# Gated delta rule: load queue reordered, and the decay-argument operand made by ScalarE instead of GpSimd

### What does this kernel compute?

```python
g = jnp.log(jnp.clip(tg * rho, 1e-06))          # log decay of each step
def step(S, inp):
    q_t, k_t, v_t, b_g, b_beta = inp
    S = S * jnp.exp(b_g)[..., None, None]
    kv = jnp.einsum('mbhk,mbhkv->mbhv', k_t, S)
    dv = (v_t[None] - kv) * b_beta[..., None]
    S = S + k_t[..., :, None] * dv[..., None, :]
    o_t = jnp.einsum('mbhk,mbhkv->mbhv', q_t, S)
    return (S, o_t)
_, ys = jax.lax.scan(step, S0, (qt, kt, vt, gt, bt))
o = jnp.einsum('tmbhv,hm->bthv', ys, mode_w)
o = o * gate
return o.reshape(B, T, H * DV) @ Wo
```

### What was edited?

The sync queue's order within a group changes: M's bounce through DRAM comes first; the second half of v, the gate and Wo of the group itself follow, where before those of the next group were loaded at the end; D's bounce comes last. The operand gm is made by ScalarE in four activations, each a copy with a per-partition scale read through a pointer, in place of one GpSimd multiplication. `masks` stands directly ahead of `decays` in ScalarE's iteration. GpSimd also clears `wo` once at the start.

```diff
                 g = h * B + i
                 ends = h == H - 1 if isinstance(h, int) else False
-                nh, ni = h + (i + 3) // B, (i + 3) % B
-                vh_h, vh_i = h + (i + 1) // B, (i + 1) % B
                 bounce_m(g + 1, par)
-                rotation_for(g + 3, nh, ni, 0, skip=ends and i >= 1)
+                rotation_for(g + 2, h + (i + 2) // B, (i + 2) % B, 1, skip=ends and i >= 2)
+                hold(rd, g * (CB - 1))
+                load_v(h, i, 1)
+                hold(ogd, g + 1)
+                load_gate(h, i)
+                hold(yp, g + 1)
+                load_wo(h)
+                rotation_for(g + 3, h + (i + 3) // B, (i + 3) % B, 0, skip=ends and i >= 1)
                 if not (ends and i == B - 1):
                     hold(rd, g * (CB - 1) + CB // 2 - 1)
-                    load_v(vh_h, vh_i, 0)
+                    load_v(h + (i + 1) // B, (i + 1) % B, 0)
                 bounce_d(g + 1, False)
-                rotation_for(g + 3, nh, ni, 1, skip=ends and i >= 1)
-                if not (ends and i == B - 1):
-                    hold(rd, g * (CB - 1) + CB - 1)
-                    load_v(vh_h, vh_i, 1)
-                    hold(ogd, g + 2)
-                    load_gate(vh_h, vh_i)
-                    hold(yp, g + 2)
-                    load_wo(vh_h)
...
+            def masks(e):
+
+                if not (isinstance(e, int) and e <= 0):
+                    stand(act, argd, e, act_stood)
+                for i in range(U):
+                    last = A(gm[:, i, :], s.c("upto"), ACT.Copy, scale=s.logdec[:, bass.ds(e, 1), i:i + 1].rearrange("p o u -> p (o u)"))
+                last.then_inc(gmd, 1)
...
+                masks(n + LAG + 1)
                 decays(n + LAG + 1)
...
-            def masks(e):
-
-                before(pool, argd, e)
-                TTT(gm[:, :, :], per_unit(s.c("upto")), scalars(s.logdec, e), ALU.mult).then_inc(gmd, 1)
...
-                masks(e + 1)
...
+            G.memset(wo[:, :], 0.0)
```

More of the change, by code:

```diff
@@ L876, in _ @@
                 load_rotation(0, 0, part, True)
[L877 to L882, removed]
+            load_v(0, 0, 0)
+            rotation_for(1, 0, 1, 0)
             bounce_m(0, None)
+            rotation_for(1, 0, 1, 1)
             rotation_for(2, 0, 2, 0)
             bounce_d(0, True)
-            rotation_for(2, 0, 2, 1)
             with sp.Fori(0, H - 1) as h:
```

### What did one profiled run look like?

The page is one execution under the profiler, slowest core; times in us unless marked ns, Lnnn a source line. Parts: engine busy times, 40 slices in busy tenths (PEclk is TensorE's granted clock), DMA queues, the critical chain, the costliest instruction groups (busy, mean ns, idle before and its releaser), DMA issues. The chain is left out here.

```text
span 3299.9 us, 115209 instructions
## 1 busy us (share of the span) xinstructions
PE 2533.4 (77%) x42835; PEld 2123.3 (64%) x42835; DVE 1800.7 (55%) x4528; ACT 1107.7 (34%) x3771; POOL 1610.7 (49%) x1718
## 2 busy tenths in 40 slices
PE   4834788888888888888888888888622389889997
PEld 3313778777777777777777787787511268755554
DVE  5632556555555565665665565665666546633333
ACT  2732333333333333333333333333221246522222
POOL 0208767666666676676776676676500025400000
PEclk7965999999999999999999999999856699989999
DMA  1383332342242233233233233222100000000000
GB/s 48 146 219 72 58 78 51 56 83 46 57 78 57 50 68 72 52 68 70 49 70 71 52 63 72 57 44 42 34 0 0 14 1 0 20 10 10 19 19 13
DMA packets 565614, 172.45 MB, mean 52 GB/s; under 512 B 479392, under 2 KB 540480, under 8 KB 564544
## 3 DMA queue, kind: packets, MB, share of 16 engines
q1 hardware_dynamic: 425664, 156.43, 20.6%
q10 hardware_dynamic: 139392, 8.67, 3.1%
HBM read 107.83 MB, written 57.15 MB: 50 GB/s over the span
## 5 line engine op out<-in xcount | busy, mean ns | idle before, releaser
L1145 POOL TENSOR_TENSOR t<-qk,tab 128x512 f32<-128x512 f32 x544 | 678.5, 1268 | 7.9 <-DMA qk<-qk_d 7.9
L1152 POOL TENSOR_TENSOR kq<-t 128x512 f32<-128x512 f32 x272 | 345.1, 1269 | 163.3 <-PE bank L950 131.5
L1064 ACT ACTIVATE u<-bank,modew 128x64 f32<-128x64 f32 x1024 | 238.1, 314 | 516.3 <-DVE u L1220 413.7
L915 PE MATMUL bank<-s,qt 64*64 64x64 f32 x8224 | 360.5, 223 | 60.2 <-issue 45.4
L915 PEld LDWEIGHTS bank<-s,qt 64*64 64x64 f32 x8224 | 304.7, 136 | 99.0 <-issue 77.7
L950 PE MATMUL bank<-kq 64*64 64x128 f32 x4336 | 329.9, 292 | 30.3 <-issue 15.7
L1056 ACT ACTIVATE kt<-bank 128x256 f32<-128x256 f32 x256 | 98.2, 384 | 631.4 <-DVE bank L1200 562.8
L1074 ACT ACTIVATE dk<-bank,lnb 128x64 f32<-128x64 f32 x1088 | 254.2, 325 | 153.4 <-PE bank L998 81.7
L950 PEld LDWEIGHTS bank<-kq 64*64 64x64 f32 x4336 | 272.3, 147 | 40.0 <-issue 39.5
L915 PE MATMUL bank<-dd,ma 64*64 64x64 f32 x4112 | 187.6, 229 | 142.6 <-DVE inv L1224 78.9
L1164 POOL TENSOR_TENSOR qg<-kq,dq 128x256 f32<-128x256 f32 x271 | 196.6, 726 | 167.9 <-ACT dq L1077 67.1
(11 more groups left out here) (350 smaller groups left out, 5434.6 us busy)
## 6 DMA issues: line engine op xcount, KB each, us to landing
d_img<-xblk SPq DMA_DIRECT2D x33, 512.0 KB, 2.6
tab<-tab_d SPq DMA_DIRECT2D x128, 128.0 KB, 3.0
qk<-qk_d SPq DMA_DIRECT2D x128, 128.0 KB, 2.7
qk<-qk_d SPq DMA_DIRECT2D x256, 64.0 KB, 2.3
dd<-d_img SPq DMA_DIRECT2D x396, 32.0 KB, 2.6
tab_d<-proj_tab SPq DMA_DIRECT2D x32, 384.0 KB, 6.5
mblk<-m_img SPq DMA_DIRECT2D x33, 256.0 KB, 2.7
qk_d<-proj_qn SPq DMA_DIRECT2D x32, 256.0 KB, 2.0
```

The source lines that it names most:

```text
L915: last = mm(out[rows, i * C:(i + 1) * C], lhsT[rows, i, :], rhs[rows, i, :], start=start, stop=stop)
L1064: last = A(u[:, i, :], w_p[:, i * C:(i + 1) * C], ACT.Copy, scale=s.modew[:, bass.ds(head, 1), i:i + 1].rearrange("p o u -> p (o u)"))
L1145: last = TTT(dst[:, :, :, :], qk[:, :, part, t].unsqueeze(2).broadcast_to([P, 2, U, C]), tab[:, part, :, t].unsqueeze(1).broadcast_to([P, ...
L1152: TTT(kq[:, slot:q + 1:q - slot, :, :], t1[:, :, :, :], t2[:, :, :, :], ALU.add).then_inc(rotd, 1)
```

### How fast was the old version?

| | before |
|---|---|
| median of 3 runs | 3302.84 us |
| profiled execution | 3301.69 us, span 3299.9 us |
| TensorE matmul busy | 2533.4 us (77%) |
| VectorE busy | 1800.7 us (55%) |
| GpSimd busy | 1610.7 us (49%) |
| ScalarE busy | 1107.7 us (34%) |
| granted TensorE clock, mean | 0.907 |

### What happened to the run time?

The kernel now needs 23.1% more time.

The kernel takes 4068.01 us (median of 4 runs, 4059.11 to 4072.16) against 3304.07 us (4 runs, 3296.97 to 3312.03): the ratio is 1.2308, with a 95% interval of 1.2272 to 1.2344. That is 764 us slower.

What follows compares the result with a forecast made beforehand. TensorE was taken to set the pace, one chunk after another: eight chunks of 8.8 us, 5.3 us and about 1 us of other waits make 76.7 us per group against 63.2, 432 us more in 32 groups: 3,735 us, range 3,600 to 3,860.

Steps and rivals of the forecast that it cites:

- 2.4 us per chunk: Delta rule: TensorE stands some 2.4 us in each chunk until ScalarE has made gm after its u activations.
- 5.3 us per group of eight: ScalarE's DMA issues, fresh x and copies ahead of gm in chunks 0, 5 and 6, less chunk 7's saving: 5.3 us.
- the sum: Delta rule on TensorE, per group of eight chunks: 8 x 8.8 + 5.3, plus about 1 us, is 76.7 us against 63.2.
- plain chunk of 8.8 us: One delta-rule chunk on TensorE: 5.6 us from its start to gm, then 3.2 us to the next chunk.
- TensorE's other waits: TensorE's waits besides that for gm: about 1 us left per group of eight chunks.
- The earlier bounce of M: M's bounce starts ahead of gate and Wo: VectorE's wait, at most 112 us in 32 groups, mostly disappears inside gm's wait.
- GpSimd's relief: GpSimd loses 0.61 us of work per chunk; it waits for the state anyway, so this buys little.
- The other side: TensorE's present waits hide ScalarE's part, the earlier bounce returns most of 3.5 us per group: about 3,220 us; faster: 6%.

### Why was the prediction wrong in size and right in direction?

**Main cause: gm, the operand of the decay argument, is made too late in ScalarE's queue.** The prediction said that in every chunk TensorE would stand and wait for gm, because ScalarE makes it behind its four u activations. It does: in the stretch from 500 to 2300 us it waited 493.4 us in 165 chunks, 2.99 us each. Made at the start of ScalarE's iteration instead, with everything else of the change in place, the kernel took 3211.32 us, 857 us less than the change (833 us by the ratios to the kernel before, 1.2308 and 0.9776) and 2.2% less than the kernel before; TensorE did not wait for gm any more, and its clock in the stretch was 0.96 again, where the change had 0.84. The prediction's 2.4 us per chunk plus 5.3 us per group of eight for DMA issues and copies comes to 3.06 us per chunk: this part of the mechanism and its size held.

**What failed: the time of TensorE's own matmuls in the sum, which took them at full clock in spite of the new wait.** The sum gave 76.7 us per group of eight chunks, 9.6 us per chunk; measured were 10.91. Its plain chunk of 8.8 us with a wait of 2.4 us leaves 6.4 us for the matmuls and the little idle time between them, read from a chunk that ran at a granted clock of 1.00. Its waits, the 3.06 us for gm and 1 us per group of others, are 3.19 us per chunk and met the measured 3.18. TensorE's busy time was 7.73 us instead of 6.4, 340 us in 256 chunks, and that is the miss of 333 us (4,068 against 3,735), but for rounding. The kernel before already needed 6.63 us for the same work, at a clock of 0.96, which is 59 of the 340 us; the change made it 7.73 us at 0.84, the other 281 us.

Two chunks of the kernel after show it. One whose matmuls ran at full clock lasted 8.59 us. The next, with a wait of about the same length (2.25 us against 2.28), lasted 10.17 us: the granted clock in the 3.7 us behind the wait was 0.57, much of that stretch at the lower of the two levels, 1.2 GHz instead of 2.4. With unused matmuls given to TensorE during the wait, the clock was 0.99, the real matmuls took 6.38 us per chunk, and the kernel took 3792.55 us, 275 us less than the change (251 us by the ratios). The matmuls' 1.35 us per chunk would be 345 us; some 70 us go to unused matmuls that outlast the wait. That this run lies inside the forecast range of 3,600 to 3,860 fits a forecast that priced the wait and not the clock.

The Trainium skill, TensorE: Matmul & The Clock Gate (What's actually happening), says that "the default state is throttled, and activity releases the throttle". The run with unused matmuls agrees: activity without any use raised the clock from 0.84 to 0.99.

**TensorE's other waits disappear.** The prediction left about 1 us of waits other than that for gm per group of eight chunks. Such idle time went from 1.27 us per chunk to 3.18 - 2.99 = 0.19 us, 1.5 us per group. This term held.

**The earlier bounce of M.** M goes through DRAM and VectorE waits for it; starting this earlier was said to be worth 112 us at most, most of it hidden by the new wait. With the new load order alone and gm still on GpSimd the kernel was 85 us faster (ratio 0.9742) and VectorE's wait for M fell from 112.4 to 3.5 us. With gm late on ScalarE, new and old order took the same (ratios 1.2308 and 1.2328). Both parts of the statement held.

**GpSimd's relief buys little.** The prediction expected little from it. 154 us of GpSimd's busy time went away. With the new load order, the kernel took 3193.67 us with gm made by GpSimd and 3211.32 us with gm made at the front of ScalarE's iteration, with overlapping intervals of the ratios.

**The other side.** The prediction's case against itself, about 3,220 us, was that TensorE's present waits already fall where gm comes late. It was wrong for this place of gm: the old idle time of 1.27 us per chunk is smaller than the new wait of 2.99. That 3,220 us is close to the 3211.32 us with gm at the front of ScalarE's iteration is luck: there gm is in time, which is not the case that the prediction made.

### What carries over to other kernels?

When work moves to an engine with time to spare, its place in that engine's queue decides, not the busy share: put it into the time in which the engine waits anyway, ahead of operations that themselves wait for the consumer's chain. Here the same four activations cost over 800 us more behind the u activations than at the front of the iteration.

Price a recurring wait on TensorE as the wait and the slower matmuls behind it. Here the second part was over a third of the loss (281 us of 764). A run with unused matmuls in the wait shows it, once the time by which they outlast the wait is taken off. Two parts of a change are to be measured apart as well: the load order's 85 us did not show in the whole.

### What did the runs show of the hardware that was not expected?

- Waits of about the same length left TensorE at different clocks: after 2.28 us the argument's four matmul records took 0.62 us together, after 2.25 us and 2.35 us 1.09 us each time.
- With unused matmuls in the wait, 3,072 more matmul records (45,907 against 42,835), with 524.5 us of busy time in the stretch of 1,800 us, made the kernel faster by 275 us.
- One 128x64 copy with a pointer scale from SBUF to SBUF took 350 ns on ScalarE behind the u activations and 383 ns at the front of the iteration; the u activations, which read PSUM, took 314. Four in a row end 1.05 to 1.11 us after the first starts, so they overlap.
